# Graph attention on one core: a second staging tile for head 1, W turned later, split parts turned as float32r

### What is the reference?

```python
# layer 0: 8 heads of 32 columns over N = 2048 rows, x and x2 and v are 2048 x 256
q, k, vv = heads(x) * 32 ** -0.5, heads(x2), heads(v)
scores = where(adj > 0, einsum('hnd,hmd->hnm', q, k), NEG_FILL)
x = layernorm(x + join(einsum('hnm,hmd->hnd', softmax(scores), vv)))
# layer 1: cosine attention over the same graph
Wh = x @ W.T
sim = where((adj > 0) | eye, Wh @ Wh.T / (norms * norms.T + 1e-8), -inf)
out = layernorm(x + softmax(sim, axis=1) @ Wh)
```

### Which lines change?

Head 1's second half is staged in `parts[0]` in place of `stage`, so its copy no longer waits for the DMAs that read `stage`; a wait on those DMAs is put ahead of GpSimd's next writing of `parts`. The loads of W and of head 1's values move behind the copies of head 1. W is turned in step 14, as a unit of its own in the two slots of `score_ps`, and copied by VectorE in place of ScalarE. The split parts are turned as float32r, with an identity of that type.

```diff
+    W_STEP = 14
...
             u.append(("prep", k))
+        if k == W_STEP:
+            u.append(("w", k))
...
+            ident_r = sb0("ident_r", [P, P], F32R)
...
+        def staging(h, i):
+            return parts[0][:].rearrange("p a r d -> p (a r d)") if (h, i) == (1, 1) else stage[:]
...
-                                     stage[r * HD:(r + 1) * HD, :].bitcast(F32)).then_inc(replicated, 16)
+                                     staging(h, i)[r * HD:(r + 1) * HD, :].bitcast(F32)).then_inc(replicated, 16)
...
             load_qk(1)
-            sp.dma_start(w_raw[:], W.rearrange("(t p) d -> p t d", p=P)).then_inc(w_landed, 16)
             load_adj(2)
             load_adj(3)
             load_v(0)
-            load_adj(4)
-            load_adj(5)
-            load_v(1)
-            load_adj(6)
-            load_adj(7)
+            for t in range(4, 8):
+                load_adj(t)
             replicate(1, 0)
             load_adj(8)
             load_adj(9)
             replicate(1, 1)
+            load_v(1)
             load_qk(2)
+            sp.dma_start(w_raw[:], W.rearrange("(t p) d -> p t d", p=P)).then_inc(w_landed, 16)
...
+            pool.wait_ge(replicated, 256)
             split(2)
...
-                    mm = pe.transpose(score_ps[:, slot, t * P:(t + 1) * P],
-                                      parts[i][:, t, :, :].bitcast(F32).rearrange("p a b -> p (a b)"), ident[:])
+                    mm = pe.transpose(score_ps[:, slot, t * P:(t + 1) * P].bitcast(F32R),
+                                      parts[i][:, t, :, :].rearrange("p a b -> p (a b)"), ident_r[:])
...
+            def turn_w(slot, n):
+                take_unit(n)
+                pe.wait_ge(w_landed, 16)
+                for it in range(KT):
+                    for ot in range(KT):
+                        mm = pe.transpose(score_ps[:, slot, it * D + ot * P:it * D + (ot + 1) * P],
+                                          w_raw[:, ot, it * P:(it + 1) * P], ident[:])
+                mm.then_inc(unit_filled, 1)
...
-            pe.wait_ge(w_landed, 16)
...
-            mm.then_inc(wt_turned, 1)
...
                 if h == 1 and i == 0:
                     dve.wait_ge(first_filled, 3)
-                else:
+                elif h > 1:
                     dve.wait_ge(replicated, (h - 1) * 256 + i * 128)
-                nc.vector.tensor_copy(stage[:], score_ps[:, slot, :]).then_inc(unit_emptied, 1)
+                nc.vector.tensor_copy(staging(h, i), score_ps[:, slot, :]).then_inc(unit_emptied, 1)
+
+            def take_w(slot, n):
+                dve.wait_ge(unit_filled, n + 1)
+                nc.vector.tensor_copy(wt[:].rearrange("p a b -> p (a b)"), score_ps[:, slot, 0:KT * D]).then_inc(unit_emptied, 1)
```

More of the change, by code:

```diff
@@ L234, in build @@
         x_landed, w_landed = sem("x_landed"), sem("w_landed")
-        wt_turned, wt_copied = sem("wt_turned"), sem("wt_copied")
         x_added, stats_made, aggregated = sem("x_added"), sem("stats_made"), sem("aggregated")
@@ L523, in _ @@
             pool.wait_ge(const_made, 1)
+            nc.gpsimd.tensor_copy(ident_r[:], ident[:]).then_inc(const_made, 1)
             nc.gpsimd.tensor_tensor(fold[:], ident[:, 0:HD], ident[:, HD:2 * HD], ALU.add).then_inc(fold_step, 1)
@@ L595, in turn_first @@
                 for t in range(8):
-                    mm = pe.transpose(banks[t // 4][:, (t % 4) * P:(t % 4 + 1) * P],
-                                      dst[:, t, :, :].bitcast(F32).rearrange("p a b -> p (a b)"), ident[:])
+                    mm = pe.transpose(banks[t // 4][:, (t % 4) * P:(t % 4 + 1) * P].bitcast(F32R),
+                                      dst[:, t, :, :].rearrange("p a b -> p (a b)"), ident_r[:])
                 mm.then_inc(first_filled, 1)
@@ L635, in turn @@
                         pe.wait_ge(dve_copied, dves(ps, pu))
-                elif u == 2:
-                    pe.wait_ge(wt_copied, 1)
-                else:
+                elif u < 2:
                     pe.wait_ge(far_q, u + 1)
@@ L678, in prepare @@
                         prep(i, *unit("prep", k), (h - 1) * 4 + i * 2 + 2)
+                    if k == W_STEP:
+                        turn_w(*unit("w", k))
                 for op in PE_ORDER.split():
@@ L696, in pv_body @@
                 mm.then_inc(pv_done, 1)
-            pe.wait_ge(const_made, 5)
+            pe.wait_ge(const_made, 6)
             for i in range(WARM):
@@ L936, in _ @@
             take_first()
-            act.wait_ge(wt_turned, 1)
-            nc.scalar.copy(wt[:].rearrange("p a b -> p (a b)"), turn_ps[2][:]).then_inc(wt_copied, 1)
             for i in range(QT):
@@ L946, in root_var @@
                 if c == 0:
-                    act.wait_ge(const_made, 5)
+                    act.wait_ge(const_made, 6)
                 nc.scalar.activation(rstd[:, c * CT:(c + 1) * CT], mean_var[:, c * CT:(c + 1) * CT, 1], ACT.Ln,
@@ L1131, in step @@
                         prep(k)
+                    elif kind == "P" and k == W_STEP:
+                        take_w(*unit("w", k))
                     elif kind == "C" and by_dve(k, i):
```

### What did one profiled run look like?

One profiled execution on the slowest core, in us unless ns is written; L12 is line 12 of the kernel. 1 busy time (PEld: TensorE's weight loads), 2 busy tenths in 40 slices (PEclk: granted clock), 3 DMA queues, 4 the chain that ended last, 5 costly groups with the idle time before them and its releaser, 6 DMA issues. The chain is left out here.

```text
span 770.4 us, 16389 instructions
## 1 busy us (share of the span) xinstructions
PE 723.4 (94%) x6248; PEld 580.4 (75%) x6248; DVE 601.7 (78%) x1059; ACT 565.6 (73%) x860; POOL 168.0 (22%) x206
## 2 busy tenths in 40 slices
PE   6869999999999999999999999998986999989895
PEld 5647777778778777787787887876655998978785
DVE  5968888888887888888888879888555768767666
ACT  4739898888888989888888988898659744525111
POOL 4129981101100200110110000014571221212121
PEclk9989999999999999999999999999998999999999
DMA  9983417502340270261132022675300000000000
GB/s 278 291 210 110 161 60 193 97 15 56 92 114 3 62 187 15 56 180 27 31 84 109 15 57 55 124 138 124 56 1 0 1 2 28 1 12 18 1 28 28
DMA packets 97372, 60.04 MB, mean 78 GB/s; under 512 B 85264, under 2 KB 89616, under 8 KB 95248
## 3 DMA queue, kind: packets, MB, share of 16 engines
q1 hardware_dynamic: 95232, 58.73, 30.3%
q10 hardware_dynamic: 2064, 0.26, 0.3%
HBM read 25.43 MB, written 10.49 MB: 47 GB/s over the span
## 5 line engine op out<-in xcount | busy, mean ns | idle before, releaser
L643 PE MATMUL turn_ps<-ident,prob 128*128 128x128 f32 x2048 | 260.8, 273 | 0.4 <-ACT pt L890 0.4
L882 ACT ACTIVATE prob<-prob,neg_max 128x2048 f32<-128x2048 f32 x128 | 257.6, 2020 | 0.8 <-DVE neg_max L1077 0.8
L643 PEld LDWEIGHTS turn_ps<-ident,prob 128*128 128x128 f32 x2048 | 237.0, 142 | 26.3 <-ACT pt L890 0.6
L890 ACT COPY pt<-turn_ps 128x512 f32<-128x512 f32 x360 | 193.8, 603 | 74.6 <-PE turn_ps L643 73.9
L623 PE MATMUL score_ps<-k_hl,q_hl 128*128 128x512 f32 x512 | 183.7, 440 | 14.2 <-DVE neg_max L1077 7.0
L1077 DVE CUSTOM_DVE_ANT_0 prob<-score_ps,mask,neg_max 128x1024 f32<-128x1024 f32 x128 | 164.3, 1284 | 31.3 <-PE score_ps L623 17.2
L1077 DVE CUSTOM_DVE_ANT_0 prob<-score_ps,mask 128x1024 f32<-128x1024 f32 x128 | 155.7, 1217 | 0.7 <-PE score_ps L623 0.4
L1104 DVE COPY pt<-turn_ps 128x512 f32<-128x512 f32 x152 | 99.5, 685 | 33.5 <-PE turn_ps L643 31.4
L694 PE MATMUL o_ps<-pt,raw_v 128*32 128x256 f32 x2048 | 125.3, 386 | 0.0
L623 PEld LDWEIGHTS score_ps<-k_hl,q_hl 128*128 128x128 f32 x512 | 77.2, 190 | 46.4 <-DVE neg_max L1077 31.7
L694 PEld LDWEIGHTS o_ps<-pt,raw_v 128*32 128x32 f32 x2048 | 60.3, 110 | 57.2 <-issue 24.6
(11 more groups left out here) (125 smaller groups left out, 598.8 us busy)
## 6 DMA issues: line engine op xcount, KB each, us to landing
adj_in<-in_adj SPq DMA_DIRECT2D x12, 1024.0 KB, 6.6
mask_kept<-mask SPq DMA_DIRECT2D x16, 512.0 KB, 4.3
q_hl<-stage SPq DMA_DIRECT2D x56, 128.0 KB, 2.4
k_hl<-stage SPq DMA_DIRECT2D x56, 128.0 KB, 2.5
attn<-in_adj SPq DMA_DIRECT2D x4, 1024.0 KB, 9.8
raw_q<-in_x SPq DMA_DIRECT2D x8, 256.0 KB, 6.3
raw_v<-in_v SPq DMA_DIRECT2D x8, 256.0 KB, 3.4
x_raw<-in_x SPq DMA_DIRECT2D x1, 2048.0 KB, 9.6
```

The source lines that it names most:

```text
L643: mm = pe.transpose(turn_ps[bank_of(s, u)][:, j * P:(j + 1) * P], prob[:, (s % 2) * QT + i, (g * TG + j) * P:(g * TG + j + 1) * P], ident[:])
L882: nc.scalar.activation(prob[:, slot, :], prob[:, slot, :], ACT.Exp, bias=neg_max[:, r, 1:2], scale=-1.0, accum_out=row_sum[:, r:r + 1]).th ...
L890: nc.scalar.copy(pt[:, g * TG:(g + 1) * TG, i * P:(i + 1) * P], turn_ps[bank_of(s, u)][:].rearrange("p (a b) -> p a b", a=TG)).then_inc(ac ...
```

### How fast was the old version?

| | before |
|---|---|
| median of 3 runs | 770.31 us |
| profiled execution, its own time | 772.22 us |
| its span | 770.4 us |
| TensorE busy | 723.4 us (94%) |
| VectorE busy | 601.7 us (78%) |
| ScalarE busy | 565.6 us (73%) |
| GpSimd busy | 168.0 us (22%) |
| copy of a 128x512 bank by VectorE, L1104, mean | 685 ns |

### Did it help?

New time over old: 0.9955, so close to no change.

The changed kernel takes 768.01 us (median of six, 765.89 to 770.56), against 771.76 for the kernel before on the same chip: ratio 0.9955, 95% interval 0.9936 to 0.9973. By this ratio it is 3.5 us less (the medians differ by 3.75). The forecast was 764.2, that is, 6.1 us less than the 770.3 that it started from, and its range ended at 768.0: 2.6 us of the forecast gain are missing, and the median of six runs of the kernel before is itself 1.5 us above the median of three from which the forecast started.

A forecast was written before the change was run, and what follows sets the result against it. VectorE was taken to set the pace in the changed stretch, TensorE to be the limit at step 14. From 770.3: -7.2 staging and W's removal, +1.0 late copies, +0.7 W, -0.5 transposes = 764.3; predicted 764.2 us, between 761.5 and 768.0.

The forecast's parts named there:

- the landing of the second half's copies: Before head 1's first scores: copies issued from about 38.8 to 43.8 us land just in time for scores at about 48.
- The 3 to 4 us: Time from issue to landing taken for head 1's second-half copies, with W and the values out of the queue.
- the float32r transposes: Turning of later heads' halves on TensorE: twelve sets of eight, 1.09 us per set before, together 0.5 us saved.
- the late copies: Head 1's second-half copies before its first scores: some gain may come back there, on average about 1 us.
- The staging term: Head 1's second-half staging: the 6.86 us VectorE wait goes; with 0.38 us from W's removal, together 7.2 us.
- The way to no gain that the prediction named: Second-half copies behind two 1 MB adj loads take 10.2 us, land at 54; time about 769.5; within 0.5% given 0.16.
- W's move: W's turning returns in step 14: 0.66 us of transposes and a 0.69 us VectorE copy, some 0.7 us in all.
- a gain of 0.38: At the start: W's removal takes away 0.38 us that VectorE waited for scores held up behind W.

### Why was the prediction wrong?

- **The step that failed is the landing of the second half's copies.** Head 1's second half was given a staging tile of its own, so that its copy by VectorE need not wait for the DMAs that read the first half. That wait went, as forecast: the copy started at 35.98 us without a wait, where it had idled 6.86 us, and the changed kernel was 8.64 us ahead at the next value products. The prediction's next step was that the DMA copies of this half, with W and the values out of the queue, would land 3 to 4 us after issue, just in time for head 1's first scores, with about 1 us lost on average. They took 8.1 to 10.9 us in the profiled execution, and TensorE stood 6.40 us.
- **Main cause of the missing gain: the order of the DMA queue.** Between the copies of the first and of the second half the queue holds two loads of adj of 1 MB each. With these two loads put behind the second half's copies the wait was gone, the copies landed in 2.4 us in the median, and the kernel took 763.27 us against 772.05 (ratio 0.9896). Holding back the small loads queued behind the copies changed nothing (768.0 us). The Trainium skill, "DMA: Bandwidth & Descriptors", section "Queues, rings and completion order", says that each DMA engine consumes the descriptors of a ring in order, and that a later one may still finish its write before an earlier one. The trace agrees, with 8.1 to 10.9 us for the copies behind the loads and 2.3 to 4.1 for those ahead of them; a copy behind the loads, issued at 39.7, landed at 47.8, before the second load did at 50.4.
- **The 3 to 4 us came from a row that mixes two cases.** The prediction took them from copies that had landed 2.5 to 10.2 us after issue in the kernel before. Those that took 2.5 to 4.2 us are the second half's, issued from 48.0 us, when the wait that the change removes had given the adj loads ahead of them time to land. Those that took 7.4 to 10.2 us are the first half's, issued from 31.8 us behind other loads of adj, and that is the case that the change makes for the second half too.
- **What measured 3.5 us is mainly the float32r transposes, a term that was mis-sized.** Put alone into the kernel before, they made it 2.8 us faster (ratio 0.9964, interval 0.9951 to 0.9978). The rest of the change without them is worth 1.0 us (ratio 0.9987, 0.9973 to 1.0001), where the forecast, less what it allowed for the late copies and for W, had 5.5. The prediction gave the transposes 0.5 us for the twelve sets of eight that turn the halves of the later heads, on the ground that the weight loads of much the same length stay beside them. But a step that holds such a set went from 9.38 to 9.14 us, and twelve of them made 2.71 us in the trace. The set went from 1.04 to 0.89 us while the weight load's own median stayed at 141 to 142 ns, so that eight of these loads, which overlap one another, did not bound it.
- **The total came nearer than its terms, and that is luck.** The staging term fell short by some 4.5 us, the transposes gave some 2.3 more than forecast, and the two misses have opposite signs.
- **The way to no gain that the prediction named is what happened to the staging tile.** It had the copies slowed by those two loads, landing at 54 us, and head 1's first scores held nearly where they were. The last copy landed at 53.1, and the scores started at 53.28, where they had started at 55.14. It was given too little weight: the loads were in the issue order that the prediction read.
- **The pause costs more than its length in its new place.** The changed kernel was 8.64 us ahead at 38.12 us and 0.59 behind at 65.15, so 9.2 us went, 6.4 of them the wait. With the loads behind the copies, and so without the wait, the same two steps took 18.08 us in place of 27.03, 9.0 less. Behind the wait the granted clock was 0.50, the 1.2 GHz level: 1.91 us for eight transposes that took 1.03 at the higher one, 1.19 and 1.20 for scores of 0.71, 2.71 for value products of 1.93, some 2.6 us in sum. In the kernel before, the same low clock (0.51) came while VectorE was busy 4.79 of 5 us, and it cost nothing there: from the staging copy to head 1's first scores took 10.81 us, and 10.80 in the run without a pause. The Trainium skill, "TensorE: Matmul & The Clock Gate", Part 1, says that an idle engine goes back to 1.2 GHz; the trace agrees, with 0.50 granted after the pause.
- **W's move was about right.** W, the weight of layer 1, is now turned in step 14, and that step is 8.70 us long in place of 8.26, so 0.44 us; the forecast was 0.7. At the start, where W had been turned, the forecast was a gain of 0.38; the changed kernel was 1.40 us ahead at the second half's transposes (34.66 against 36.06), ahead of any staging wait. No run shows how much of that is W's.

### What carries over to other kernels?

When a wait on a DMA is removed by giving it another buffer, ask which later work reads what that DMA writes and when it will land: here the wait moved there, as 2 MB of loads were still ahead in the queue. Read a DMA's time to landing together with what was queued ahead of it, and ask whether the change keeps that. Order a queue by when its data is needed, and not by when its sources are ready: the two adj loads could be issued 9 us later (42.4 against 33.3), with 0.7 us of waiting for their masks, while the copies behind them held up TensorE, VectorE and ScalarE. Transposes of data that is already float32r are cheap to try in that type when TensorE bounds the step, since the gain repeats in each step that has them.

### What did the runs show of the hardware that was not expected?

- A set of eight 128x128 transposes took 1.04 us as float32 and 0.89 as float32r, with weight loads of 141 and 142 ns: each matmul 273 ns and 252 in the median. Over twelve steps that TensorE bounds, that shortened each by 0.23 us on average, more than the 0.15 of the set itself; VectorE's waits for these twelve sets fell from 12.3 to 9.5 us in all, which is 0.23 each. Where the other 0.08 comes from stays open.
- A copy of 128 KB inside SBUF landed in 2.4 us with nothing large ahead in the queue and in up to 10.9 us behind 2 MB of loads; the moved wait was 6.4, 4.4 and 3.2 us in three profiles of kernels with the same loads ahead of it in the queue. With the wait gone, the spread of the times shrank from 4.7 us (six runs, 765.89 to 770.56) to 0.55 (four runs, 763.15 to 763.70).
